# S4 and feed-forward tower: the next norm moved beside the feed-forward, its scaling on ScalarE, phases interleaved

## The chip, the cores and the metric

The kernel runs on one core of one Trainium2 chip. The metric is the device time of one execution in microseconds: median 3896.19 us of three runs (3892.29 to 3903.47). The changed stage is one of many in the kernel; all others stay as they are.

## The reference, cut to what matters

Input `x` is 32 sequences of 128 positions with 128 features each. Each of four layers applies two S4 sub-layers to the normed input (a long convolution by FFT, gelu, a linear map to 256, a gate), adds the input, and applies a gated feed-forward to a second norm. After the fourth layer the kernel adds the tower's output to the residual `h`, and two more norms follow.

```python
def _layer_norm(x, w, b):
    mu = jnp.mean(x, axis=-1, keepdims=True)
    var = jnp.var(x, axis=-1, keepdims=True)
    return (x - mu) * jax.lax.rsqrt(var + 1e-05) * w + b

def _s4_layer(u, logA_re, A_im, C_re, C_im, log_dt, D, ow, ob):
    ...
    y = jnp.fft.irfft(jnp.fft.rfft(u, n=n, axis=1) * jnp.fft.rfft(K.T, n=n, axis=0)[None], n=n, axis=1)[:, :Lq]
    y = jax.nn.gelu(y + u * D)
    z = y @ ow.T + ob
    a, g = jnp.split(z, 2, axis=-1)
    return a * jax.nn.sigmoid(g)
for i in range(DEPTH):                    # 4
    h = _layer_norm(x, ln1_w[i], ln1_b[i])
    for j in range(S4_DEPTH):             # 2
        h = _s4_layer(h, ...)
    x = h + x
    h = _layer_norm(x, ln2_w[i], ln2_b[i])
    z = h @ ff_w1[i].T + ff_b1[i]
    a, g = jnp.split(z, 2, axis=-1)
    x = a * jax.nn.silu(g) @ ff_w2[i].T + ff_b2[i] + x
```

## The kernel before, in words

The stage is `stage_l0_attn` (L538). `core.x` keeps the 4096 positions in SBUF for the whole stage as [128 positions, 32 sequences, 128 features], and `u`, of the same shape, holds what the S4 sub-layers read and write. Work goes in chunks of `G` = 4 sequences, a tile of 128 x 512, and there are `NCH` = 8 chunks. All matmuls are fp32, and each one, the transposes apart, is two instructions on TensorE.

There is no planner. Each engine has its own order, written out by hand, and semaphores tie the engines together. A layer first makes 16 S4 steps (`S4_STEPS`): steps 0 to 7 are the chunks of the first sub-layer, steps 8 to 15 those of the second. Then come 8 feed-forward chunks.

An S4 step is a pipeline over four engines. TensorE makes the forward transform of a chunk (`forward`, L656) into the PSUM tile `l0a_ps_a`. VectorE multiplies it with the kernel's spectrum, four products of 128 x 512 (`product`, L729). GpSimd makes a difference and a sum of them, the real and the imaginary half of the spectrum (`total`, L796 and L798). TensorE transforms back (`inverse`, L669), ScalarE applies gelu (L821), TensorE projects to 256 columns (`project`, L682), VectorE adds the bias (`add_bias`, L739), ScalarE makes the tanh (L828), and VectorE forms the gate and writes the chunk back to `u` (`gate`, L745). TensorE goes forward(i), inverse(i-1), project(i-2); VectorE goes product(i), gate(i-3), add_bias(i-2).

In the first sub-layer VectorE also makes the layer norm of the chunks to come. For two chunks ahead it takes the statistics (L484 to L492), for one chunk ahead it scales. GpSimd raises variance + eps to the power -1/2 (`rstd`, L496). `scale_affine` needs two passes of four instructions of 128 x 128: L511 subtracts the mean and multiplies by the norm's weight row, L517 multiplies by the reciprocal deviation and adds the bias row. At the end of a feed-forward only the norms of chunks 0 and 1 of the next layer are made (`begin`, L717).

The feed-forward takes, for a chunk, statistics and `rstd` as above (its own tiles, `l0a_ff...`), the scaling on VectorE (`scale`, L503) into `l0a_xn`, four transposes (L1015), a copy on ScalarE that applies the norm's weight and bias per row (`copy_t`, L982), four pairs of up-projections (L1032), silu (L994) and gate (L923) for each, the down-projection of 16 matmuls (L1044), and the residual add (L930). GpSimd adds the S4 result to `x` ahead of the statistics (`add_s4`, L874) and the output bias after the scaling (`add_b2`, L882). In the last layer the feed-forward also makes the two norms that follow the tower (`first` and `second`, in `follow`), over `core.h`.

Two loops carry the order: VectorE's first sub-layer,

```python
for i in range(1, NCH):
    if i + 1 < NCH:
        self.scale(dve, d, i + 1)
    if i + 2 < NCH:
        self.statistics(dve, d, i + 2)
    self.product(dve, d, i, i % 2)
    if i >= 3:
        self.gate(dve, d, i - 3, (i - 3) % 2)
    if i >= 2:
        self.add_bias(dve, d, i - 2, i % 2)
```

and TensorE's feed-forward chunk: up 0, up 1, transposes of the next chunk, down-projection of the chunk before, up 2, up 3.

## Time and profile before

| what | value |
|---|---|
| median of three runs | 3896.19 us (3892.29 to 3903.47) |
| span of the profiled execution (the only time recorded of it) | 3891.2 us |
| busy in that span: PE, DVE, ACT, POOL | 2502.3, 2173.5, 1038.4, 1716.4 us |
| the changed stage, first to last vector instruction | 341.94 to 1253.53 us |

PE is TensorE's matmuls, PEld its weight loads, DVE VectorE, ACT ScalarE, POOL GpSimd. The busy shares of the whole span mix stages with different limits, so the stage has to be read by itself, and within it the two S4 sub-layers and the feed-forward apart. A row of the timeline gives start, duration, engine, line, what is written from what, a count of instructions run together, and in brackets the idle time before it and what ended it. "PEq" is TensorE's sequencer.

### The profile page before, as it was taken

How to read it: one execution, taken by the hardware profiler on the slowest of the kernel's cores; microseconds unless marked ns; L12 is line 12 of the kernel's file. 1: busy time of each engine (PE TensorE's matmuls, PEld its weight loads, DVE VectorE, ACT ScalarE, POOL GpSimd, SP SyncE). 2: the span in 40 equal slices, each digit the busy share in tenths (PEclk: the TensorE clock that was granted, in tenths of full speed). 3: DMA queues.
4: the chain of work that ended last, by engine and by line, in shares of the span. 5: the costliest groups of instructions: out<-in, count | busy, mean ns of one | idle time of the engine just before them, and what ended most of it. 6: DMA issues, size and time to landing. Idle time of an engine off the chain costs nothing. (4 is left out here: it accounts for less than half of the span.)

```text
span 3891.2 us, 47664 instructions
## 1 busy us (share of the span) xinstructions
PE 2502.3 (64%) x13858; PEld 1923.2 (49%) x13868; DVE 2173.5 (56%) x6097; ACT 1038.4 (27%) x2054; POOL 1716.4 (44%) x1646
## 2 busy tenths in 40 slices
PE   0004888979796981299545982668514388477994
PEld 0002656555564761199323772646413366356993
DVE  8996758586766776011587862267624586400114
ACT  0000221312121540255232532334211111233552
POOL 3552424233343431555333424457456643374552
PEclk9996999989998995599766985889755698798997
DMA  9401000000000000377200003400014410115776
GB/s 127 99 0 42 1 9 0 1 9 1 9 0 5 1 3 11 98 210 214 76 2 6 1 3 95 142 4 1 4 36 133 127 29 2 35 53 179 225 224 168
DMA packets 246261, 231.96 MB, mean 60 GB/s; under 512 B 45337, under 2 KB 212671, under 8 KB 245824
## 3 DMA queue, kind: packets, MB, share of 16 engines
q1 hardware_dynamic: 218496, 187.74, 19.0%
q0 software_dynamic: 23360, 39.95, 3.1%
q10 hardware_dynamic: 4224, 2.10, 0.2%
q8 instruction: 85, 1.39, 0.1%
q14 instruction: 96, 0.79, 0.1%
HBM read 170.96 MB, written 66.81 MB: 61 GB/s over the span
## 5 line engine op out<-in xcount | busy, mean ns | idle before, releaser
L1032 PE MATMUL l0a_ps_a<-l0a_xt,l0a_w 128*128 128x512 f32 x512 | 236.3, 607 | 4.6 <-DVE l0a_mid L923 4.6
L669 PEld LDWEIGHTS l0a_ps_t<-l0a_dft,l0a_spec 128*128 128x128 f32 x1024 | 138.2, 216 | 118.3 <-POOL l0a_spec L798 107.3
L669 PE MATMUL l0a_ps_t<-l0a_dft,l0a_spec 128*128 128x128 f32 x1024 | 150.1, 307 | 71.8 <-POOL l0a_spec L798 71.2
L457 PE MATMUL s4k_ps_t<-ident,s4k_ker 128*128 128x128 f32 x8 | 2.8, 388 | 286.8 <-DVE s4k_ker L429 284.3
L2081 POOL DMA_INDIRECT returned<-l3f_ex_yout,l3f_ex_back x158 | 155.3, 983 | 65.6 <-issue 65.1
L656 PE MATMUL l0a_ps_a<-l_u,l0a_dft 128*128 128x512 f32 (+1 forms) x256 | 132.4, 643 | 65.6 <-DVE l_u L517 65.6
L1853 POOL DMA_INDIRECT slots_in<-l3f_sh_staged,l3f_to x128 | 124.3, 971 | 113.7 <-DVE l3f_sh_staged L1844 77.4
L2012 DVE TENSOR_SCALAR l3f_ex_back<-l3f_ex_xin 128x2 int32<-128x2 f32 x79 | 13.4, 169 | 282.9 <-PE l3f_ex_ps_o L1962 250.5
L729 DVE TENSOR_TENSOR l0a_prods<-l0a_ps_a,s_kf 128x512 f32<-128x512 f32 x256 | 158.9, 683 | 18.5 <-PE l0a_ps_a L656 16.4
L796 POOL TENSOR_TENSOR l0a_spec<-l0a_prods 128x512 f32<-128x512 f32 x64 | 97.2, 1518 | 150.0 <-DVE l0a_prods L729 145.4
L1962 PEld LDWEIGHTS l3f_ex_ps_o<-l3f_ex_weights,l3f_ex_mid 128*128 128x128 f32 x1264 | 153.4, 192 | 4.2
L1032 PEld LDWEIGHTS l0a_ps_a<-l0a_xt,l0a_w 128*128 128x128 f32 x512 | 93.5, 193 | 122.2 <-issue 102.1
L1962 PE MATMUL l3f_ex_ps_o<-l3f_ex_weights,l3f_ex_mid 128*128 128x128 f32 x1264 | 153.8, 275 | 0.0
L923 DVE SCALAR_TENSOR_TENSOR l0a_mid<-l0a_ps_a,l0a_ff_b,l0a_sg 128x512 f32<-128x512 f32 x128 | 95.9, 750 | 103.1 <-ACT l0a_sg L994 103.0
L1995 ACT ACTIVATE l3f_ex_mid<-l3f_ex_ps_u,l3f_ex_weights 128x256 f32<-128x256 f32 x316 | 124.0, 475 | 107.8 <-PE l3f_ex_ps_u L1952 87.3
L1952 PE MATMUL l3f_ex_ps_u<-l3f_ex_xt,l3f_ex_weights 128*128 128x256 f32 x632 | 150.7, 382 | 0.0
L994 ACT ACTIVATE l0a_sg<-l0a_ps_a,l0a_ff_b 128x512 f32<-128x512 f32 x128 | 87.5, 687 | 236.3 <-PE l0a_ps_a L1032 236.2
L2081 POOL DMA_INDIRECT returned<-l0f_ex_yout,l0f_ex_back x128 | 126.0, 984 | 53.3 <-issue 52.8
L457 PEld LDWEIGHTS s4k_ps_t<-ident,s4k_ker 128*128 128x128 f32 x8 | 1.3, 172 | 288.7 <-issue 156.8
L2012 DVE TENSOR_SCALAR l0f_ex_back<-l0f_ex_xin 128x2 int32<-128x2 f32 x64 | 11.1, 173 | 236.0 <-PE l0f_ex_ps_o L1962 236.0
L682 PE MATMUL l0a_ps_o<-l0a_out_w,l0a_gel 128*128 (+1 forms) x512 | 126.5, 391 | 3.9 <-DVE l0a_z L739 3.9
L1044 PEld LDWEIGHTS l0a_ps_o<-l0a_w,l0a_mid 128*128 128x128 f32 x1024 | 121.7, 197 | 8.8 <-issue 4.9
(648 smaller groups left out, 7412.7 us busy)
## 6 DMA issues: line engine op xcount, KB each, us to landing
l3f_ex_weights<-in_L_ffn_packed_dram SPq DMA_DIRECT2D x79, 514.0 KB
l0f_ex_weights<-in_L_ffn_packed_dram SPq DMA_DIRECT2D x64, 514.0 KB
l1f_ex_weights<-in_L_ffn_packed_dram SPq DMA_DIRECT2D x23, 514.0 KB
slots_in<-zero SPq DMA_DIRECT2D x1, 10191.0 KB, 95.8
l3f_ex_xin<-slots_in SPq DMA_DIRECT2D x79, 129.0 KB
l0f_ex_xin<-slots_in SPq DMA_DIRECT2D x64, 129.0 KB
returned<-zero SPq DMA_DIRECT2D x1, 8192.0 KB, 118.3
l3f_co_y<-returned SPq DMA_DIRECT2D x32, 256.0 KB
```

The costliest lines, as they stand in the source:

```text
L656: last = nc.tensor.matmul(self.ps_ri[:, k, m, :], self.dft[:, table, :], flat(chunk(self.u, i & (NCH - 1))), start=True, stop=True)
L669: last = nc.tensor.matmul(self.ps_y[:, k, P * g:P * g + P], self.spec[:, k, m, g, :], self.dft[:, table, :], start=(m == 0), stop=(m == 1))
L682: last = nc.tensor.matmul(self.ps_z[:, g // 2, 2 * P * (g % 2):2 * P * (g % 2) + 2 * P], self.gel[:, k, g, :], self.out_w[:, bass.ds(layer ...
L729: last = self.nc.vector.tensor_tensor(self.prods[:, k, n, :, :], self.ps_ri[:, k, m, :].rearrange("p (g n) -> p g n", n=P), part(c), ALU.mult)
L796: nc.gpsimd.tensor_tensor(self.spec[:, k, 0, :, :], self.prods[:, k, 0, :, :], self.prods[:, k, 1, :, :], ALU.subtract)
L1032: last = nc.tensor.matmul(self.ps_u[:, t, part, :], self.w1[:, col:col + P], self.xt[:, i % 2, :], start=True, stop=True)
L1044: last = nc.tensor.matmul(self.ps_o[:, i % 2, P * g:P * g + P], self.mid[:, i % 2, m, P * g:P * g + P], self.w2[:, m, :], start=(m == 0), ...
L1853: self.nc.gpsimd.indirect_dma_start(self.core.slots_in, bass.IndirectOffsetOnAxis(self.r.to[:, b, k:k + 1], 0), self.staged[:, b % self.ST ...
L1952: last = nc.tensor.matmul(ps_u[:, k % 2, m // 2, BS * (m % 2):BS * (m % 2) + BS], w1s[:, k, P * m:P * m + P], xt[:, k % 2, :], start=True, ...
L1962: last = nc.tensor.matmul(ps_o[:, k % 2, P * t:P * t + P], mid[:, k % 2, m, P * t:P * t + P], w2s[:, k, m, :], start=(m == 0), stop=(m == ...
L1995: last = nc.scalar.activation(mid[:, k % 2, m, :], ps_u[:, k % 2, m // 2, BS * (m % 2):BS * (m % 2) + BS], func, bias=b1s[:, k, m:m + 1])
L2081: nc.gpsimd.indirect_dma_start(core.returned[0:last_row + 1, :], bass.IndirectOffsetOnAxis(back[:, k, t:t + 1], 0), yout[:, k, t, :], None ...
```

## The change

The four layers are written out as one order per engine (`l0_tensor`, `l0_scalar`, `l0_gpsimd`, `l0_vector`) over both phases, in place of a loop over layers with S4 first and feed-forward after. Within it:

- A norm (`SplitNorm`) no longer scales on VectorE. VectorE computes an offset, minus mean times reciprocal deviation (one 128 x 4 instruction), and ScalarE scales with four 128 x 128 instructions that take scale and offset as pointers. For S4, the weight and bias rows follow on GpSimd, two passes of 128 x 512 (`affine`, L908 and L910 of the changed kernel).
- The norm of the next layer's S4 chunks 0 to 5 is made during the feed-forward, one chunk behind the residuals; chunks 6 and 7 (`LATE`) in the first S4 steps. In the first layer it runs beside the S4 steps, as there is no feed-forward ahead.
- The feed-forward's norm of a chunk is made one chunk earlier than before: ScalarE scales chunk i+1 ahead of the first silu of chunk i, statistics run two chunks ahead.
- The spectrum is handed over in halves: product, total and inverse have one semaphore for the real and one for the imaginary half.
- At the border from S4 to feed-forward the last S4 steps are interleaved with the first up-projections on all engines.
- The last two norms (`first`, `second`) also scale on ScalarE, spread over the chunks of the last feed-forward.

```diff
-class Norm:
+class SplitNorm:
+    def rstd(self, pool, n):
+        pool.wait_ge(self.var_done, n + 1)
+        if n >= 2:
+            pool.wait_ge(self.applied, n - 1)
+        self.nc.gpsimd.tensor_tensor(self.rs[:, n % 2, :], self.ve[:, n % 2, :], self.core.neg_half[:, 0:G],
+                                     ALU.pow).then_inc(self.rstd_done, 1)
+    def offset(self, dve, n):
+        k = n % 2
+        dve.wait_ge(self.rstd_done, n + 1)
+        self.nc.vector.scalar_tensor_tensor(out=self.nb[:, k, :], in0=self.mv[:, k, :, 0], scalar=-1.0,
+                                            in1=self.rs[:, k, :], op0=ALU.mult, op1=ALU.mult).then_inc(self.offset_done, 1)
+    def apply(self, act, out, x, n):
+        k = n % 2
+        act.wait_ge(self.offset_done, n + 1)
+        for g in range(G):
+            last = self.nc.scalar.activation(out[:, g, :], x[:, g, :], ACT.Identity, bias=self.nb[:, k, g:g + 1],
+                                             scale=self.rs[:, k, g:g + 1])
+        last.then_inc(self.applied, 1)
...
+    def affine(self, pool, d, c):
+        nc, n, uc = self.nc, NCH * d + c, chunk(self.u, c)
+        row = lambda k: self.norm_rows[:, k, d:d + 1, :].broadcast_to((P, G, P))
+        pool.wait_ge(self.norm.applied, n + 1)
+        nc.gpsimd.tensor_tensor(uc, uc, row(0), ALU.mult).then_inc(self.weighted, 1)
+        pool.wait_ge(self.weighted, n + 1)
+        nc.gpsimd.tensor_tensor(uc, uc, row(1), ALU.add).then_inc(self.normed, 1)
...
     def product(self, dve, d, i):
+        for half, pairs in enumerate((((0, 0), (1, 1)), ((0, 1), (1, 2)))):
+            if n >= 2:
+                dve.wait_ge(self.spec_done[half], n - 1)
...
+            last.then_inc(self.prod_done[half], 1)
...
+def l0_scalar(act, s4, ff):
...
+        for i in range(NCH):
+            if i and i + 1 < NCH:
+                ff.apply_norm(act, d, i + 1)
+            ff.silu(act, d, i, 0)
+            if i == 0:
+                s4.tanh(act, d, N - 1)
+            ff.silu(act, d, i, 1)
+            if i + 1 < NCH:
+                ff.copy_t(act, d, i + 1)
+            if d + 1 < DEPTH and i >= 2:
+                s4.apply_norm(act, d + 1, i - 2)
+            if d + 1 == DEPTH and i >= 3:
+                ff.apply_first(act, i - 3)
+            ff.silu(act, d, i, 2)
+            ff.silu(act, d, i, 3)
...
+def l0_vector(dve, s4, ff):
...
+        for i in range(1, NCH):
+            ff.gate(dve, d, i, 0)
+            if i + 2 < NCH:
+                ff.statistics(dve, d, i + 2)
+            ff.gate(dve, d, i, 1)
+            if d + 1 < DEPTH and i >= 2:
+                s4.offset(dve, d + 1, i - 2)
...
+            ff.residual(dve, d, i - 1)
+            ff.gate(dve, d, i, 2)
+            if i + 2 < NCH:
+                ff.offset(dve, d, i + 2)
...
+            ff.gate(dve, d, i, 3)
+            if d + 1 < DEPTH:
+                s4.statistics(dve, d + 1, i - 1)
```

The order on VectorE, in a step of the first sub-layer of the second layer. Before (L729 product, L745 gate, L739 bias, L511 and L517 scaling, L484 to L492 statistics):

```order
L729 TENSOR_TENSOR l0a_prods<-l0a_ps_a,s_kf 128x512 x4
L745 SCALAR_TENSOR_TENSOR l_u<-l0a_th,l0a_z 128x512
L739 TENSOR_TENSOR l0a_z<-l0a_ps_o,l0a_out_b 128x1024
L511 SCALAR_TENSOR_TENSOR l_u<-x,l0a_s4mv,l0a_norm_rows 128x128 x4
L517 SCALAR_TENSOR_TENSOR l_u<-l_u,l0a_s4rs,l0a_norm_rows 128x128 x4
L484 BN_STATS l0a_s4stats<-x 128x6 x4
L487 MEMSET l0a_s4turn 128x1
L489 BN_AGGR l0a_s4mv<-l0a_s4stats 128x2 x4
L492 TENSOR_SCALAR l0a_s4ve<-l0a_s4mv 128x4
```

In the changed kernel, steps 3 to 5 of the same sub-layer (L920 product, L558 offset, L961 gate, L946 bias):

```order
L920 TENSOR_TENSOR l0a_prods<-l0a_ps_a,s_kf 128x512 x4
L558 SCALAR_TENSOR_TENSOR l0a_s4nb<-l0a_s4mv,l0a_s4rs 128x4
L961 SCALAR_TENSOR_TENSOR l_u<-l0a_th,l0a_z 128x512
L946 TENSOR_TENSOR l0a_z<-l0a_ps_o,l0a_out_b 128x1024
L920 TENSOR_TENSOR l0a_prods<-l0a_ps_a,s_kf 128x512 x4
L961 SCALAR_TENSOR_TENSOR l_u<-l0a_th,l0a_z 128x512
L946 TENSOR_TENSOR l0a_z<-l0a_ps_o,l0a_out_b 128x1024
```

The scaling passes are gone, and from the fifth step on the statistics too; one short offset stands between product and gate of step 3.

ScalarE at the border from S4 to feed-forward of the first layer. Before (L982 copy of the transposed chunk, L828 tanh, L994 silu):

```order
L982 ACTIVATE l0a_xt<-l0a_ps_t,l0a_norm_cols 128x512
L828 ACTIVATE l0a_th<-l0a_z 128x512
L994 ACT_TABLE_LOAD
L994 ACTIVATE l0a_sg<-l0a_ps_a,l0a_ff_b 128x512 x2
L982 ACTIVATE l0a_xt<-l0a_ps_t,l0a_norm_cols 128x512
L994 ACTIVATE l0a_sg<-l0a_ps_a,l0a_ff_b 128x512 x4
```

In the changed kernel (L1037 copy, L938 gelu, L955 tanh, L565 scaling, L1060 silu):

```order
L1037 ACTIVATE l0a_xt<-l0a_ps_t,l0a_norm_cols 128x512
L938 ACTIVATE l0a_gel<-l0a_ps_t 128x512
L955 ACTIVATE l0a_th<-l0a_z 128x512
L565 ACTIVATE l0a_xn<-x,l0a_ffnb,l0a_ffrs 128x128 x4
L1060 ACT_TABLE_LOAD
L1060 ACTIVATE l0a_sg<-l0a_ps_a,l0a_ff_b 128x512
L955 ACTIVATE l0a_th<-l0a_z 128x512
L1060 ACTIVATE l0a_sg<-l0a_ps_a,l0a_ff_b 128x512
L1037 ACTIVATE l0a_xt<-l0a_ps_t,l0a_norm_cols 128x512
L1060 ACTIVATE l0a_sg<-l0a_ps_a,l0a_ff_b 128x512 x2
```

The last gelu and two tanhs now stand behind the first copy, one of them between the first two silus; the scaling of chunk 1 stands ahead of the first silu. There is one table load in either order, ahead of the first silu.

GpSimd in the middle of a feed-forward of the first three layers. Before (L496 power, L882 output bias, L874 adds the S4 result):

```order
L496 TENSOR_TENSOR l0a_ffrs<-l0a_ffve,neg_half 128x4
L882 TENSOR_TENSOR x<-x,l0a_ff_b 128x512
L874 TENSOR_TENSOR x<-x,l_u 128x512
```

In the changed kernel, one chunk (L908 and L910 the rows of the S4 norm, L552 powers, L1016 output bias):

```order
L908 TENSOR_TENSOR l_u<-l_u,l0a_norm_rows 128x512
L910 TENSOR_TENSOR l_u<-l_u,l0a_norm_rows 128x512
L552 TENSOR_TENSOR l0a_ffrs<-l0a_ffve,neg_half 128x4
L1016 TENSOR_TENSOR x<-x,l0a_ff_b 128x512
L552 TENSOR_TENSOR l0a_s4rs<-l0a_s4ve,neg_half 128x4
```

The S4 result is added earlier, during the last S4 steps and ahead of the feed-forward's first chunk; two passes and a second power take its place.

## Rows read from the trace of the kernel before

**Rows 1.** The page: its first line.

```profile
span 3891.2 us, 47664 instructions
```

**Rows 2.** Timeline of VectorE, first and last of the stage: start, duration, engine, work.

```profile
341.94 0.87 DVE L484 BATCH_NORM_STATS2 l0a_s4stats<-x 128x6 f32<-128x128 f32 x4 [0.54 <-PEq L567]
...
1251.17 2.36 DVE L503 TENSOR_SCALAR l_u<-x,l0a_secondmv,l0a_secondrs 128x128 f32<-128x128 f32 x8
```

**Rows 3.** Windows: stretch, its length, busy PE, PEld, DVE, ACT, POOL; PEclk, DMA.

```profile
597.90:624.50 26.60, 18.13 (x86) 13.60 (x85) 26.33 (x66) 3.68 (x6) 11.67 (x9) 0.94 0.00 1
636.20:670.20 34.00, 32.00 (x166) 23.39 (x165) 25.86 (x37) 6.79 (x12) 16.76 (x12) 1.00 0.00 0
502.60:551.20 48.60, 45.11 (x209) 27.28 (x208) 22.61 (x66) 14.12 (x21) 10.51 (x9) 1.00 0.00 1
```

**Rows 4.** Timeline of VectorE, one step of the first sub-layer, layer 2.

```profile
597.99 2.48 DVE L729 TENSOR_TENSOR l0a_prods<-l0a_ps_a,s_kf 128x512 f32<-128x512 f32 x4
...
602.12 2.24 DVE L511 SCALAR_TENSOR_TENSOR l_u<-x,l0a_s4mv,l0a_norm_rows 128x128 f32<-128x128 f32 x4
...
605.45 0.86 DVE L484 BATCH_NORM_STATS2 l0a_s4stats<-x 128x6 f32<-128x128 f32 x4
...
606.85 2.48 DVE L729 TENSOR_TENSOR l0a_prods<-l0a_ps_a,s_kf 128x512 f32<-128x512 f32 x4
```

**Rows 5.** Timeline of TensorE, second sub-layer of layer 2.

```profile
645.39 1.88 PE L656 MATMUL l0a_ps_a<-l_u,l0a_dft 128*128 x4
647.11 2.00 PE L669 MATMUL l0a_ps_t<-l0a_dft,l0a_spec 128*128 128x128 f32 x16
648.95 1.89 PE L682 MATMUL l0a_ps_o<-l0a_out_w,l0a_gel 128*128 x8
650.67 1.88 PE L656 MATMUL l0a_ps_a<-l_u,l0a_dft 128*128 x4
653.22 2.05 PE L669 MATMUL l0a_ps_t<-l0a_dft,l0a_spec 128*128 128x128 f32 x16 [0.67 <-POOL l0a_spec L798]
```

**Rows 6.** Timeline of TensorE, one feed-forward chunk of layer 1.

```profile
506.38 0.66 PE L1015 MATMUL l0a_ps_t<-ident,l0a_xn 128*128 128x128 f32 x4 [0.88 <-DVE l0a_xn L503]
506.88 3.74 PE L1044 MATMUL l0a_ps_o<-l0a_w,l0a_mid 128*128 128x128 f32 x32
510.45 7.21 PE L1032 MATMUL l0a_ps_a<-l0a_xt,l0a_w 128*128 128x512 f32 x16
518.53 0.66 PE L1015 MATMUL l0a_ps_t<-ident,l0a_xn 128*128 128x128 f32 x4 [0.87 <-DVE l0a_xn L503]
```

**Rows 7.** Timeline of TensorE, marks: projection 13, third transposes of layers 1 and 4.

```profile
455.40 1.89 PE L682 MATMUL l0a_ps_o<-l0a_out_w,l0a_gel 128*128 x8
...
482.09 0.66 PE L1015 MATMUL l0a_ps_t<-ident,l0a_xn 128*128 128x128 f32 x4 [0.87 <-DVE l0a_xn L503]
...
1144.46 0.65 PE L1015 MATMUL l0a_ps_t<-ident,l0a_xn 128*128 128x128 f32 x4 [0.87 <-DVE l0a_xn L503]
```

**Rows 8.** Lines by form: work, count; busy us, mean ns of one; idle before it.

```profile
L994 ACT ACTIVATE l0a_sg<-l0a_ps_a,l0a_ff_b 128x512 f32<-128x512 f32 x128 | 87.5, 687 | 236.3 <-PE l0a_ps_a L1032 236.2
L882 POOL TENSOR_TENSOR x<-x,l0a_ff_b 128x512 f32<-128x512 f32 x32 | 40.6, 1268 | 25.6 <-DVE l0a_xn L503 25.6
L496 POOL TENSOR_TENSOR l0a_s4rs<-l0a_s4ve,neg_half 128x4 f32<-128x4 f32 x32 | 32.5, 1016 | 168.4 <-DVE l0a_s4ve L492 168.4
L982 ACT ACTIVATE l0a_xt<-l0a_ps_t,l0a_norm_cols 128x512 f32<-128x512 f32 x32 | 24.8, 776 | 29.0 <-PE l0a_ps_t L1015 29.0
L2627 ACT ACTIVATE l1s_ohalf<-l1s_ps_o,l1a_tie_up 128x128 f32<-128x128 f32 x32 | 11.9, 370 | 49.6 <-PE l1s_ps_o L2579 47.3 <-DVE l1s_obig L2669 2.3
L994 ACT ACT_TABLE_LOAD x4 | 5.1, 1283 | 0.1
```

**Rows 9.** Source view of L745 (min/median/max ns), and lines view of L240.

```profile
L745 DVE SCALAR_TENSOR_TENSOR l_u<-l0a_th,l0a_z x64: 675/682/1822, 379.8 to 1130.4; 128x512 f32<-128x512 f32 x40, 128x512 f32 x24
...
L240 DVE TENSOR_TENSOR s4k_tmp<-s4k_coef,s4k_zb 128x512 f32<-128x512 f32 x64 | 102.7, 1677 | 0.2
```

More of the change, by code:

```diff
@@ new lines, in product @@
+    def product(self, dve, d, i):
+        n, k, layer = S4_STEPS * d + i, i % 2, i // NCH + 2 * d
+        dve.wait_ge(self.dft_done, n + 1)
+        part = lambda m: self.kf[:, m, layer:layer + 1, :].broadcast_to((P, G, P))
+        for half, pairs in enumerate((((0, 0), (1, 1)), ((0, 1), (1, 2)))):
+            if n >= 2:
+                dve.wait_ge(self.spec_done[half], n - 1)
+            for j, (m, c) in enumerate(pairs):
+                last = self.nc.vector.tensor_tensor(self.prods[:, k, 2 * half + j, :, :],
+                                                    self.ps_ri[:, k, m, :].rearrange("p (g n) -> p g n", n=P), part(c), ALU.mult)
+            last.then_inc(self.prod_done[half], 1)
@@ new lines, in copy_t, with up @@
+    def copy_t(self, act, d, i):
+        n = NCH * d + i
+        act.wait_ge(self.tr_done, n + 1)
+        if n >= 2:
+            act.wait_ge(self.up_done, 4 * (n - 1))
+        self.nc.scalar.activation(self.xt[:, i % 2, :], self.ps_t[:, i % 2, :], ACT.Identity,
+                                  bias=self.norm_cols[:, 1, d:d + 1],
+                                  scale=self.norm_cols[:, 0, d:d + 1]).then_inc(self.xt_done, 1)
+    def up(self, pe, d, i, m):
+        n, t = NCH * d + i, m % 2
+        if m == 0:
+            pe.wait_ge(self.xt_done, n + 1)
+        if 4 * n + m >= 2:
+            pe.wait_ge(self.mid_done, 4 * n + m - 1)
+        if i == 0 and m < 2:
+            pe.wait_ge(self.s4.prod_done[1], S4_STEPS * (d + 1) - 1 + m)
+        for part in range(2):
+            col = P * (4 * part + m)
+            last = self.nc.tensor.matmul(self.ps_u[:, t, part, :], self.w1[:, col:col + P], self.xt[:, i % 2, :],
+                                         start=True, stop=True)
+        last.then_inc(self.up_done, 1)
@@ new lines, in down @@
+    def down(self, pe, d, i):
+        n = NCH * d + i
+        pe.wait_ge(self.mid_done, 4 * n + 4)
+        if n >= 2:
+            pe.wait_ge(self.res_done, n - 1)
+        if i == 0:
+            pe.wait_ge(self.s4.z_done, S4_STEPS * (d + 1))
+        for g in range(G):
+            for m in range(4):
+                last = self.nc.tensor.matmul(self.ps_o[:, i % 2, P * g:P * g + P],
+                                             self.mid[:, i % 2, m, P * g:P * g + P], self.w2[:, m, :],
+                                             start=(m == 0), stop=(m == 3))
+        last.then_inc(self.down_done, 1)
```

646 lines of the change are left out of this document (310 added, 336 removed).

## The prediction, made before the changed kernel was run

> **What bounds the kernel now.** I read the page first, for the span [rows 1], then the trace between the first and the last vector instruction of the changed stage [rows 2]: 341.94 to 1253.53 us, 911.6 us or 23% of the span. Nothing outside it is touched, so the work is to find what a step of this stage costs now and what stays when the change has moved the norms. Three stretches of the windows view [rows 3] show three different limits. In the first sub-layer VectorE is busy for 26.3 of 26.6 us (three steps); in the second TensorE is, for 32.0 of 34.0 us (six steps); in the feed-forward TensorE again, for 45.1 of 48.6 us (four chunks).
>
> First sub-layer: VectorE's timeline over one step [rows 4] has no idle entry. Product, gate and bias take from 597.99 to 602.12, the two scaling passes to 605.45, the next statistics to 606.85, where the next product starts: 8.86 us a step, 4.73 of them for the norm. TensorE is busy for only 18.1 of the 26.6 us [rows 3]. Second sub-layer, the same TensorE work without the norm [rows 5]: forward 1.72, inverse 1.84, projection 1.72, so 5.28 us from one forward to the next; every second step adds a wait of 0.67 us for GpSimd's spectrum. Feed-forward [rows 6]: transposes 0.50, down-projection 3.57, four pairs of up-projections 7.21, together 11.28 us, and 0.87 us of waiting for the scaled chunk: 12.15 us a chunk.
>
> From the third group of transposes of the first layer to that of the fourth [rows 7] there are 662.4 us, so 220.8 us a layer. TensorE's work is 16 x 5.28 + 8 x 11.28 = 174.7. The excess of 46.1 can be placed: 8 steps x 3.58 (28.6), 4 waits of 0.67 (2.7), 7 of 0.87 (6.1), and the border from S4 to feed-forward. There, from the projection of step 13 (455.40 + 1.72) to the third transposes (482.09), 25.0 us pass [rows 7] for 17.1 us of work (two transposes, one inverse, two projections, six up-projections): 7.9. That is 45.3 of 46.1.
>
> **The change, part by part.** *Norm off VectorE.* Per S4 chunk VectorE loses both scaling passes and gains one 128x4 instruction; statistics move, for three layers, into the feed-forward. TensorE is late next, with 5.28 us a step, since VectorE's own step falls to 602.12 - 597.99 = 4.1 us plus any wait. Gain 28.6 us a layer.
>
> *Where it goes.* ScalarE scales a chunk with four 128x128 instructions. None with scale and bias pointers is in this stage; the nearest are a 128x128 one of 370 ns and a 128x512 one of 776 ns with both pointers [rows 8]. So a chunk costs between 1.5 and 3.1 us; I take 1.6, by the row of equal size. A feed-forward chunk then asks of ScalarE 4 x 0.69 + 0.78 + 2 x 1.6 = 6.7 of 11.28 us (9.7 by the dear end): hidden. Queued behind each scaling is the next silu. Those behind which it stands are silu 0, whose gate is needed only after transposes and down-projection (4.1 us later), and silu 2, which waits for the down-projection anyway. GpSimd gains two 128x512 passes of 1.27 us per S4 chunk [rows 8], so 2.5 + two powers 2.0 + bias add 1.3 = 5.8 of 11.28 us: hidden, where the feed-forward covers it.
>
> *Feed-forward.* The scaled chunk is made a chunk early, so 0.87 x 7 = 6.1 us a layer should go.
>
> *Spectrum in halves.* In the second sub-layer GpSimd starts after two of four products, 1.2 us earlier. The wait of 0.67 should close: 2.7 us a layer.
>
> *Border from S4 to feed-forward.* ScalarE's scaling of chunk 1 (1.6) and the table load (1.28, [rows 8]) now stand ahead of silu 0, and the last tanh ahead of silu 1. Counted from the end of projection 13: bias 14 ends at 5.5, tanh 14 at 6.2, scaling at 8.0, table at 9.3, silu 0 at 10.0; on VectorE gate 0, S4 gate 14 and bias 15 follow to 12.5; tanh 15, silu 1 and gate 1 to 14.7. TensorE would have reached up-projection 3 at 11.5 and starts it 3.3 us late; 0.6 more is lost behind the chunk-2 norm. I take 3.9 of today's 7.9 us; ends 0 and 7.9. A rule of the Trainium skill speaks against this order: "ScalarE: Activation LUTs", What ACT_TABLE_LOAD costs, gives some 2.66 us for every switch of table set and advises to finish one set before the next; silu, tanh, silu would be two more switches a layer, by estimate 21 us over the stage. The instruction order printed ahead has one load at this place and none ahead of the tanh or the second silu, so I add nothing.
>
> *Border from feed-forward to S4.* Chunks 0 to 5 are ready before the first forward, the products fit behind the down-projection: 0, with 2.0 us a layer as an allowance for waits I do not see (three layers).
>
> *First layer.* No feed-forward covers its norm. GpSimd's step is then four 128x512 passes at 1.23, a power 1.0, and some 0.5 of waits: 6.45 us. The first spectrum starts 11.5 us after 341.94 (statistics twice 1.4, power 1.0, scaling 1.6, two passes 2.5, forward 1.9, half a product, hand-overs), five steps at 6.45, one at 5.5, nine at 5.33 lead to 97.2 us for the last; its forward ended 1.5 earlier, projection 13 follows 3.6 later, and 21.0 - 0.5 to the third transposes: 119.8 us against 140.15 (482.09 - 341.94).
>
> *Sum.* First layer 140.2 - 119.8 = 20.4. Three layers at 174.7 + 3.9 + 2.0 = 180.6: 662.4 - 541.8 = 120.6. End: 1253.53 - 1144.46 = 109.1 now; then the rest of the chunks (90.2 - 11.8 = 78.4), allowance 2.0, and the last two norms in three rounds of statistics 1.4, power 1.0, offset 0.2 and scaling 1.6, with 1.7 for the residual and GpSimd's add = 14.3: 94.7, gain 14.4. Together 155.4 us, so a span of 3735.8. The median of the runs lies 5.0 us above the profiled span; taken from it: **3741 us**.
>
> **The rivals.** *A, the shared port (0.12).* A gate reads two SBUF tensors and has been seen at 1822 ns against 682 [rows 9], and the first scaling pass of rows 4 took 2.24 instead of 1.14, both while GpSimd ran one instruction. If the gate now waits for two of them each step, VectorE's step is 4.1 + 2.2 + 0.2 = 6.5 us, 1.2 over TensorE, in 59 steps: +71, 3812 us. Against it: when both engines always had work, a VectorE instruction took 1677 ns and not more [rows 9], so they took turns. The Trainium skill, "SBUF — State Buffer", SBUF: two separate sides, calls the pair of ports an exclusive lock held for the whole instruction; by that rule the gate is blocked outright, which is this rival's case if GpSimd goes twice, and no cost if once.
>
> *B, feed-forward keeps its 12.15 us (0.15).* The scaling delays silus 0 and 1 so far that TensorE waits as today: +27, 3768 us.
>
> *C, the norm is not ahead at the borders between layers (0.08).* GpSimd's passes for chunk 0 or 1 come late, and the first forwards wait some 10 us, about the norm of two chunks (2 x 4.73) as now on the path: 3 x 10, 3771 us.
>
> *D, slower (0.03).* VectorE's queue now holds offsets that wait for GpSimd's power, which is queued behind two passes waiting for ScalarE's scaling, queued behind a silu that waits for TensorE, which waits for a gate behind the offset. If the power of a chunk comes later than its gate 2 the ring runs once per chunk: two passes, two powers, a bias add, 5.8 us in series: 31 x 5.8 = +180, 3921 us. I count 4.5 us of slack before this decides.
>
> **How the numbers follow.** The forecast holds 0.62: with no stall at the border and no allowance it gives 3741 - 16 - 8 - 5 (first layer at TensorE's pace) or some 3710, with the border as today 3757. B and C together reach 3798. The range 3708 to 3800 leaves out A and D, 0.15. A difference under 0.3% (12 us) can't be told from none: faster by more 0.96 (forecast, A, B, C, less a little), within it 0.01, slower 0.03. TensorE's clock is taken at its upper level of 2.4 GHz throughout, as the granted 1.00 in the second and third stretch shows; the first has 0.94 with its waits [rows 3].
>
> **What would show it.** Right: first-sub-layer forwards of layers 2 to 4 5.3 us apart, transposes 11.3 apart, no wait for `s4` norms at a layer's start, 180 us a layer, VectorE idle in every step. Wrong at A: gates of 2 us or more and VectorE without gaps; at B: transposes 12 us apart, silu late behind scaling; at C: forwards waiting for GpSimd's second pass; at D: gates waiting behind offsets for GpSimd's power. A step over 6 us in layers 2 to 4, or a stage of over 830 us, would break the forecast.

## The result, and the profile after

The changed kernel took 3744.32 us (median of 4 runs, 3743.02 to 3753.48) against 3894.24 us before: a ratio of 0.9618, 95% interval 0.96 to 0.9635. The forecast was 3741 us, range 3708 to 3800. The page of the profiled execution begins:

```profile
span 3742.1 us, 46981 instructions
## 1 busy us (share of the span) xinstructions
PE 2456.5 (66%) x13868; PEld 1904.5 (51%) x13868; DVE 2067.4 (55%) x5729; ACT 1156.2 (31%) x2374; POOL 1798.6 (48%) x1710
```

The stage itself, first row of VectorE and last row of ScalarE in their timelines:

```profile
340.86 0.87 DVE L538 BATCH_NORM_STATS2 l0a_s4stats<-x 128x6 f32<-128x128 f32 x4 [0.54 <-PEq L599]
...
1099.66 1.65 ACT L565 ACTIVATE l_u<-x,l0a_secondnb,l0a_secondrs 128x128 f32<-128x128 f32 x4 [1.31 <-DVE l0a_secondnb L558]
```

So 760.45 us where it had 911.59 [rows 2]: 151.1 less; the spans differ by 149.1. The rest of the kernel, which no edit touches, differs by up to 14 us between executions (span less stage: 2979.6 before, 2981.7 after, 2973.9 to 2987.9 in the twelve experiments), so everything below is read within the stage.

Granted clock and busy time in two stretches of the second layer, S4 and feed-forward (columns as in [rows 3], which they answer):

```profile
555.00:620.00 65.00, 64.07 (x339) 49.19 (x338) 56.38 (x85) 16.27 (x28) 43.88 (x32) 1.00 0.00 1
646.00:712.00 66.00, 66.00 (x312) 41.28 (x311) 39.40 (x151) 35.84 (x71) 27.53 (x24) 1.00 0.00 1
```

TensorE is busy without a gap in the feed-forward, and with one gap in S4. VectorE, which had hardly any idle time in the first sub-layer, is now idle for 8.6 of the 65 us. TensorE's timeline over a step of the first sub-layer (it answers [rows 4, 5]), the one wait within the S4 steps of the layer, and a feed-forward chunk ([rows 6]):

```profile
559.91 1.88 PE L860 MATMUL l0a_ps_a<-l_u,l0a_dft 128*128 128x512 f32 x4
561.62 1.95 PE L873 MATMUL l0a_ps_t<-l0a_dft,l0a_spec 128*128 128x128 f32 x16
563.41 1.89 PE L886 MATMUL l0a_ps_o<-l0a_out_w,l0a_gel 128*128 128x256 f32 x8
565.14 1.88 PE L860 MATMUL l0a_ps_a<-l_u,l0a_dft 128*128 128x512 f32 x4
...
570.37 1.88 PE L860 MATMUL l0a_ps_a<-l_u,l0a_dft 128*128 128x512 f32 x4
573.17 2.30 PE L873 MATMUL l0a_ps_t<-l0a_dft,l0a_spec 128*128 128x128 f32 x16 [0.92 <-POOL l0a_spec L930]
...
577.03 1.88 PE L860 MATMUL l0a_ps_a<-l_u,l0a_dft 128*128 128x512 f32 x4
...
657.30 0.60 PE L1028 MATMUL l0a_ps_t<-ident,l0a_xn 128*128 128x128 f32 x4
657.73 3.74 PE L1081 MATMUL l0a_ps_o<-l0a_w,l0a_mid 128*128 128x128 f32 x32
661.31 7.21 PE L1051 MATMUL l0a_ps_a<-l0a_xt,l0a_w 128*128 128x512 f32 x16
668.36 0.60 PE L1028 MATMUL l0a_ps_t<-ident,l0a_xn 128*128 128x128 f32 x4
```

A step takes 5.23 us (565.14 - 559.91) in both sub-layers, a chunk 11.06 us (668.36 - 657.30). The step with the wait takes 6.66 us (577.03 - 570.37): the forecast had named a step over 6 us in layers 2 to 4 as a sign against itself, and there is one such step a layer, which costs 1.4 us. Most of what is left stands at the border from S4 to feed-forward, four waits that all layers show alike:

```profile
628.06 1.88 PE L1051 MATMUL l0a_ps_a<-l0a_xt,l0a_w 128*128 128x512 f32 x4
630.93 1.97 PE L886 MATMUL l0a_ps_o<-l0a_out_w,l0a_gel 128*128 128x256 f32 x8 [1.00 <-DVE l0a_z L946]
...
635.83 1.98 PE L1051 MATMUL l0a_ps_a<-l0a_xt,l0a_w 128*128 128x512 f32 x4 [0.77 <-DVE l0a_mid L1068]
639.58 3.70 PE L1051 MATMUL l0a_ps_a<-l0a_xt,l0a_w 128*128 128x512 f32 x8 [1.77 <-DVE l0a_mid L1068]
644.42 1.98 PE L1051 MATMUL l0a_ps_a<-l0a_xt,l0a_w 128*128 128x512 f32 x4 [1.14 <-DVE l0a_mid L1068]
646.24 0.60 PE L1028 MATMUL l0a_ps_t<-ident,l0a_xn 128*128 128x128 f32 x4
```

and in the first layer, where GpSimd waits for ScalarE's scaling (L565), which starts only when the tanh ahead of it in ScalarE's queue is done. The first row is ScalarE's tanh, the second its scaling, the third GpSimd's first pass, the fourth VectorE's offset, which starts 0.03 us behind that pass and ends with it, the fifth the forward that waits for GpSimd's second pass:

```profile
385.03 0.63 ACT L955 ACTIVATE l0a_th<-l0a_z 128x512 f32<-128x512 f32 x1 [5.14 <-DVE l0a_z L946]
385.57 1.63 ACT L565 ACTIVATE l_u<-x,l0a_s4nb,l0a_s4rs 128x128 f32<-128x128 f32 x4
...
387.28 1.26 POOL L908 TENSOR_TENSOR l_u<-l_u,l0a_norm_rows 128x512 f32<-128x512 f32 x1 [1.31 <-ACT l_u L565]
387.31 1.25 DVE L558 SCALAR_TENSOR_TENSOR l0a_s4nb<-l0a_s4mv,l0a_s4rs 128x4 f32<-128x4 f32 x1
...
390.34 3.27 PE L860 MATMUL l0a_ps_a<-l_u,l0a_dft 128*128 128x512 f32 x4 [2.40 <-POOL l_u L910]
```

### The profile page after: what moved, and what is told of

The parts are those of the page before. It is cut to its first block and busy times, and to the rows that moved or that the text cites. A ratio compares the mean times of both kernels' runs of the same rounds, so it can differ in the third digit from the quotient of the medians.

```text
span 3742.1 us, 46981 instructions
## 1 busy us (share of the span) xinstructions
PE 2456.5 (66%) x13868; PEld 1904.5 (51%) x13868; DVE 2067.4 (55%) x5729; ACT 1156.2 (31%) x2374; POOL 1798.6 (48%) x1710
## 5 line engine op out<-in xcount | busy, mean ns | idle before, releaser
L930 POOL TENSOR_TENSOR l0a_spec<-l0a_prods 128x512 f32<-128x512 f32 x128 | 182.0, 1444 | 72.4 <-DVE l0a_prods L920 72.0
L920 DVE TENSOR_TENSOR l0a_prods<-l0a_ps_a,s_kf 128x512 f32<-128x512 f32 x256 | 158.6, 683 | 35.8 <-PE l0a_ps_a L860 35.8
L860 PE MATMUL l0a_ps_a<-l_u,l0a_dft 128*128 128x512 f32 x256 | 125.8, 618 | 57.3 <-POOL l_u L910 57.3
L873 PEld LDWEIGHTS l0a_ps_t<-l0a_dft,l0a_spec 128*128 128x128 f32 x1024 | 124.9, 193 | 35.6 <-issue 32.7
L873 PE MATMUL l0a_ps_t<-l0a_dft,l0a_spec 128*128 128x128 f32 x1024 | 128.3, 277 | 3.3 <-POOL l0a_spec L930 3.0
L2050 ACT ACTIVATE l0f_ex_mid<-l0f_ex_ps_u,l0f_ex_weights 128x256 f32<-128x256 f32 x256 | 100.3, 474 | 86.6 <-PE l0f_ex_ps_u L2007 70.2
L2017 PEld LDWEIGHTS l0f_ex_ps_o<-l0f_ex_weights,l0f_ex_mid 128*128 128x128 f32 x1024 | 124.3, 192 | 3.4
L2017 PE MATMUL l0f_ex_ps_o<-l0f_ex_weights,l0f_ex_mid 128*128 128x128 f32 x1024 | 124.6, 275 | 0.0
```

The costliest lines, as they stand in the source:

```text
L860: last = nc.tensor.matmul(self.ps_ri[:, k, m, :], self.dft[:, table, :], flat(chunk(self.u, i % NCH)), start=True, stop=True)
L873: last = nc.tensor.matmul(self.ps_y[:, k, P * g:P * g + P], self.spec[:, k, m, g, :], self.dft[:, table, :], start=(m == 0 and g == 0), st ...
L920: last = self.nc.vector.tensor_tensor(self.prods[:, k, 2 * half + j, :, :], self.ps_ri[:, k, m, :].rearrange("p (g n) -> p g n", n=P), par ...
L930: nc.gpsimd.tensor_tensor(self.spec[:, k, half, :, :], self.prods[:, k, 2 * half, :, :], self.prods[:, k, 2 * half + 1, :, :], op).then_in ...
L2017: last = nc.tensor.matmul(ps_o[:, k % 2, P * t:P * t + P], mid[:, k % 2, m, P * t:P * t + P], w2s[:, k, m, :], start=(m == 0), stop=(m == ...
L2050: last = nc.scalar.activation(mid[:, k % 2, m, :], ps_u[:, k % 2, m // 2, BS * (m % 2):BS * (m % 2) + BS], func, bias=b1s[:, k, m:m + 1])
```

## The experiments

Each is the changed kernel with an edit, read from the trace of one execution. The table gives the stage in three parts, by the start of the third transposes of a layer as in [rows 7]: from the stage's start to those of layer 1, a layer (mean of three), and from those of layer 4 to the end.

| kernel | first | a layer | end | stage |
|---|---|---|---|---|
| before | 140.15 | 220.79 | 109.07 | 911.59 |
| forecast | 119.8 | 180.6 | 94.7 | 756.2 |
| changed kernel | 125.71 | 179.66 | 95.75 | 760.45 |
| spectrum whole | 129.06 | 187.93 | 95.75 | 788.61 |
| feed-forward scaling late | 123.07 | 183.72 | 99.34 | 773.58 |
| norm in S4 steps | 125.67 | 188.02 | 95.74 | 785.46 |
| S4 scaling on VectorE | 125.67 | 178.92 | 95.76 | 758.18 |
| all scaling on VectorE | 129.17 | 183.53 | 94.83 | 774.59 |
| scaling twice | 133.72 | 186.82 | 112.03 | 806.21 |
| border apart | 124.76 | 180.71 | 95.77 | 762.66 |
| first layer's order | 119.03 | 179.66 | 95.76 | 753.78 |
| border's order | 117.73 | 174.13 | 95.75 | 735.86 |
| end's order | 121.76 | 179.67 | 91.51 | 752.27 |
| all three | 113.92 | 174.12 | 91.52 | 727.81 |
| all three, S4 scaling on VectorE | 113.29 | 173.39 | 91.51 | 724.97 |

Layers of one and the same order agree within 0.02 us (179.66 to 179.67 in the changed kernel and in two runs whose edits lie outside them). The first part has a spread of its own: with the same order to the third transposes it is 121.76 to 125.71. The first forwards run at the lower level of TensorE's clock for a longer or shorter time; from 341 to 366 us the granted clock is 0.68 in the changed kernel and 0.78 in the one with another end. So differences up to 4 us there prove nothing.

**Spectrum whole.**

```diff
 def total(self, pool, d, i):
+    pool.wait_ge(self.prod_done[1], n + 1)
     for half, op in enumerate((ALU.subtract, ALU.add)):
-        pool.wait_ge(self.prod_done[half], n + 1)
 def inverse(self, pe, d, i):
+    pe.wait_ge(self.spec_done[1], n + 1)
     for m, table in enumerate((INV_COS, INV_SIN)):
-        pe.wait_ge(self.spec_done[m], n + 1)
```

> The changed kernel with the spectrum handed over whole again: GpSimd starts its difference only after all four products, TensorE its inverse only after both halves. My step for the halves: before, the inverse waited 0.67 us at every second step; both sub-layers now run at TensorE's pace, so the wait should come back in 32 of 64 steps, 32 x 0.67 = 21 us, and the stage grows from 760.5 us (340.86 to 1101.31) to about 781. Rival (slack): with the norm gone from VectorE the products come early enough by themselves and the stage stays within 3 us of 760.

Measured: 8.3 us a layer, 28 in all (3.4 of them in the first part). The wait is there, mostly at every second step as expected, but it is 0.39 in the second sub-layer, 0.46 to 2.15 behind GpSimd's passes for chunks 5 to 7, and 1.19 where GpSimd adds the S4 result. TensorE's timeline:

```profile
580.63 2.02 PE L873 MATMUL l0a_ps_t<-l0a_dft,l0a_spec 128*128 128x128 f32 x16 [2.15 <-POOL l0a_spec L930]
...
591.72 2.02 PE L873 MATMUL l0a_ps_t<-l0a_dft,l0a_spec 128*128 128x128 f32 x16 [0.39 <-POOL l0a_spec L930]
```

So the halves are worth more than the 2.7 us a layer that I gave them: they are also the cover of GpSimd's new passes.

**Feed-forward scaling late.**

```diff
-            if i and i + 1 < NCH:
-                ff.apply_norm(act, d, i + 1)
             ff.silu(act, d, i, 0)
+            if i and i + 1 < NCH:
+                ff.apply_norm(act, d, i + 1)
```

> The changed kernel with ScalarE's scaling of feed-forward chunk i+1 moved from ahead of the first silu of chunk i to behind it, where VectorE's scaling stood. My step for the feed-forward: the transposes then wait again, 0.69 (silu) + 1.65 (scaling) + about 0.3 of hand-overs - 1.72 (second up-projections) = 0.9 us, in 6 chunks of 4 layers: +22 us, stage about 782, transposes 12.0 us apart. Rival (the lead of a chunk is not what removed the wait, ScalarE is fast enough anyway): transposes stay 11.1 apart and the stage within 3 us of 760.

Chunks are 11.87 us apart (684.37 - 672.50 below), the transposes wait 0.6, and a layer grows by 4.1, the end by 3.6: 13 us in all, where I expected 22. The lead of a chunk did remove the wait; it is worth 0.8 us in five intervals, not 0.9 in six.

```profile
672.50 0.66 PE L1028 MATMUL l0a_ps_t<-ident,l0a_xn 128*128 128x128 f32 x4 [0.60 <-ACT l0a_xn L565]
...
684.37 0.65 PE L1028 MATMUL l0a_ps_t<-ident,l0a_xn 128*128 128x128 f32 x4 [0.59 <-ACT l0a_xn L565]
```

**Norm in S4 steps, on the new engines.**

```diff
-            if d == 0 and i + 2 < NCH:
+            if i + 2 < NCH:
                 s4.apply_norm(act, d, i + 2)
...
-            if d + 1 < DEPTH and i >= 2:
+            if d + 1 < DEPTH and 2 <= i < 4:
                 s4.apply_norm(act, d + 1, i - 2)
```

and the same for offset, statistics, power and rows.

> New engines, old place: scaling on ScalarE and GpSimd as in the change, but chunks 2 to 7 of the next layer's S4 norm made again in the S4 steps (as the first layer does), only chunks 0 and 1 during the feed-forward. My theory is that place and engine are both needed, since GpSimd then has four passes and a power a step: the six steps should go at 6.3 to 7.8 us in place of 5.23, with about 4 us until the third forward: 10 to 14 us a layer, three layers: +30 to +42, stage 790 to 802. Rival (taking the scaling off VectorE was enough): stage within 5 us of 760.

8.4 us a layer, 25 in all: less than expected, but far from nothing. The forwards wait for GpSimd's second pass; the longest step of layer 2 is 8.20 us (578.87 - 570.67), part of it a lower clock (a forward of 2.77 us for 1.98):

```profile
570.67 2.77 PE L844 MATMUL l0a_ps_a<-l_u,l0a_dft 128*128 128x512 f32 x4 [2.00 <-POOL l_u L894]
...
578.87 1.98 PE L844 MATMUL l0a_ps_a<-l_u,l0a_dft 128*128 128x512 f32 x4 [1.04 <-POOL l_u L894]
```

**S4 scaling on VectorE, in the new place** (layers 2 to 4).

```diff
-                s4.offset(dve, d + 1, i - 2)
+                s4.scale(dve, d + 1, i - 2)
...
-                s4.apply_norm(act, d + 1, i - 2)
...
-                s4.affine(pool, d + 1, i - 3)
```

`scale` holds the two passes of before, L511 and L517.

> Old engine, new place: the S4 norms of layers 2 to 4 are scaled by VectorE in two passes (as before the change), at the places where the change has the offset, so chunks 0 to 5 during the feed-forward. VectorE then has per chunk 4 gates 3.0, residual 0.7, two statistics 2.8, scaling 3.4 to 4.5: 9.9 to 11.0 of 11.06 us. My theory (the place gives most of the gain): gate 2 stands behind the scaling, which the transposes and the down-projection (4.0 us) cover nearly: +0.5 us in 18 chunks, +9, stage 765 to 775. Rival (it is the engine): VectorE becomes the bound of the feed-forward, +3.4 us in 18 chunks, +61, stage about 820.

Neither: 0.74 us a layer less than the changed kernel. Chunks stay at 11.06 us, and the wait of 0.92 us for GpSimd's spectrum is gone with GpSimd's passes. For the S4 norm the new place is enough, and the move to ScalarE and GpSimd cost a little.

**All scaling on VectorE**: the feed-forward's too, in place of its offset.

```diff
 def offset(self, dve, d, i):
-        self.norm.offset(dve, NCH * d + i)
...
+            last = self.nc.vector.tensor_scalar(self.xn[:, k, g, :], x[:, g, :], norm.mv[:, k, g, 0:1],
+                                                norm.rs[:, k, g:g + 1], ALU.subtract, ALU.mult)
```

> New place, old engine for both norms: as the run with the S4 scaling on VectorE, and the feed-forward's scaling on VectorE too, at the place of its offset, a chunk ahead; only the last two norms and the first layer's S4 norm stay on ScalarE. Per chunk VectorE then has gates 3.0, residual 0.7, two statistics 2.8, S4 scaling 3.4, feed-forward scaling 1.15: 11.05 us of a chunk of 11.06, and GpSimd blocks some of it. My theory (the engine matters only where VectorE fills up): the 18 chunks with both norms grow by 0.3 to 1.0 us: +5 to +18, stage 763 to 776. Rival (the place is all): within 3 us of 758, where the run with only the S4 scaling on VectorE stands.

4.6 us a layer more than the run before it, 16.4 in all: the size that I expected, but not where. The chunks stay at 11.06 us even with VectorE busy for 41.01 of 44.23 us (first row below; then the run with only the S4 scaling on VectorE, the changed kernel, and the run with scaling twice, each in its own windows view over four chunks of the second layer):

```profile
664.14:708.37 44.23, 44.23 (x210) 27.62 (x208) 41.01 (x149) 13.67 (x20) 13.05 (x13) 1.00 0.00 1
```

```profile
656.02:700.24 44.22, 44.22 (x209) 27.60 (x208) 37.59 (x137) 19.34 (x36) 13.06 (x13) 1.00 0.00 1
```

```profile
657.30:701.53 44.23, 44.23 (x210) 27.61 (x209) 28.00 (x109) 25.93 (x52) 20.52 (x19) 1.00 0.00 1
```

```profile
672.19:718.65 46.46, 44.53 (x209) 27.75 (x210) 25.77 (x108) 37.45 (x85) 20.82 (x20) 1.00 0.00 1
```

The time is lost at the border, where GpSimd works at the same time (two adds in a row, 2.48 us from 632.43): VectorE's scaling takes 2.94 us there and 1.11 within the feed-forward. From the start of projection 13 to the third transposes of layer 2 (the window below) TensorE needs 27.61 us, busy for 21.15 at a granted clock of 0.94; the run before it needs 23.87, busy for 19.18 at 1.00. So some 2 us of the loss are the clock's.

```profile
625.43:653.04 27.61, 21.15 (x72) 12.07 (x73) 20.59 (x54) 9.24 (x14) 14.18 (x12) 0.94 0.00 1
```

```profile
632.56 2.94 DVE L1008 TENSOR_SCALAR l0a_xn<-x,l0a_ffmv,l0a_ffrs 128x128 f32<-128x128 f32 x4 [0.98 <-POOL l0a_ffrs L552]
...
671.46 1.11 DVE L1008 TENSOR_SCALAR l0a_xn<-x,l0a_ffmv,l0a_ffrs 128x128 f32<-128x128 f32 x4
```

**Scaling twice on ScalarE.**

```diff
 def apply(self, act, out, x, n):
...
+        for g in range(G):
+            self.nc.scalar.activation(self.spare[:, k, g, :], x[:, g, :], ACT.Identity, ...
         for g in range(G):
```

> The changed kernel with every scaling on ScalarE done twice, the first time into a spare tile, so that its result comes 1.63 us later everywhere. ScalarE then has 4 x 0.68 + 0.77 + 2 x 3.26 = 10.0 of 11.06 us in a feed-forward chunk. My theory (the scaling is hidden with room to spare in the feed-forward, and is on the path only at the border, in the first layer and at the end): chunks stay within 0.3 us of 11.06, the border grows by 1.6 to 3.3 a layer (+10), the first layer by 6, the end by 7: stage 775 to 790 in place of 760.5. Rival B (the scaling delays the silus and ScalarE sets the chunk): chunks of 12 us or more, another +28, stage over 805.

In layers 1 to 3 chunks of 11.6 us: between the two. With ScalarE busy for 37.45 of 46.46 us (last of the four windows above) the first up-projections of a chunk wait 0.48 us for a gate of the chunk before. In the last layer, where ScalarE also scales for the two last norms, rival B's case occurs: two chunks take 14.5 and 16.2 us, since their transposes wait 2.85 and 3.31 us for ScalarE's scaling. The end grows by 16.3 us where I expected 7, and with it the stage, 806.2 us, comes out in the rival's range, not in mine. The longer wait, and the last row of the stage:

```profile
1100.69 0.66 PE L1032 MATMUL l0a_ps_t<-ident,l0a_xn 128*128 128x128 f32 x4 [3.31 <-ACT l0a_xn L569]
...
1145.65 1.63 ACT L569 ACTIVATE l_u<-x,l0a_secondnb,l0a_secondrs 128x128 f32<-128x128 f32 x4
```

So a scaling that cost as much as the dear end of my estimate (3.1 us, [rows 8]) would not have been free. One at 1.63 is free in layers 1 to 3; in the last layer the transposes of the changed kernel wait 0.24 us for it twice.

**Border apart.**

```diff
-        ff.transpose(pe, d, 0)
         s4.inverse(pe, d, N - 1)
         s4.project(pe, d, N - 2)
+        ff.transpose(pe, d, 0)
+        s4.project(pe, d, N - 1)
...
         ff.up(pe, d, 0, 0)
-        s4.project(pe, d, N - 1)
```

and ScalarE's and VectorE's order with it.

> The changed kernel with the border from S4 to feed-forward in the order of before: the last projection, bias, tanh and gate of S4 ahead of the first up-projections, silu and gate. My step for the border: the interleaving took the loss there from 7.9 to 3.9 us by forecast (its four waits sum to 4.7 in the changed kernel), so +3.2 a layer: stage +13, about 773. Rival (the waits there are a chain of latencies that the order doesn't shorten): within 3 us of 760.

Only 1.1 us a layer. The windows from the start of projection 13 to the third transposes of layer 1, in the kernel before, this run, the changed kernel (there layer 1 too), and the run with the border's order that follows (layer 2):

```profile
455.40:482.09 26.69, 20.89 (x75) 11.84 (x73) 18.18 (x56) 9.83 (x14) 13.14 (x10) 0.94 0.00 0
```

```profile
439.30:464.90 25.60, 20.94 (x74) 12.12 (x73) 14.50 (x36) 12.57 (x23) 12.67 (x10) 0.93 0.00 1
```

```profile
442.70:466.57 23.87, 19.19 (x75) 11.42 (x74) 15.06 (x36) 12.43 (x23) 12.62 (x10) 1.00 0.00 1
```

```profile
613.62:631.94 18.32, 18.32 (x74) 11.39 (x73) 13.93 (x36) 12.52 (x24) 12.67 (x10) 1.00 0.00 1
```

Length less busy TensorE is 4.66 us with the border apart and 4.68 in the changed kernel: the interleaving removed no wait. What it saved there is 1.75 us of slower matmuls, since the granted clock is 0.93 in the one and 1.00 in the other. In layer 2 TensorE even waits less with the border apart (24.60 - 20.79 = 3.81 us), and loses 1.60 by its clock, again 0.93: 0.7 us in all.

**First layer's order.**

```diff
-            if d == 0 and i + 2 < NCH:
-                s4.apply_norm(act, d, i + 2)
             s4.gelu(act, d, i)
+            if d == 0 and i + 3 < NCH:
+                s4.apply_norm(act, d, i + 3)
             if i:
                 s4.tanh(act, d, i - 1)
```

> The changed kernel with one move in the first layer: ScalarE scales chunk i+3 ahead of the tanh of step i-1, in place of behind it. The first layer came out 5.9 us longer than my sum, with steps of 7.8 us where GpSimd's own work is 6.45. My theory is that these steps are a ring: scaling behind tanh behind bias behind a gate that GpSimd blocks, and GpSimd then waiting 1.3 to 2.3 us for the scaling. So three to four steps fall to 6.5 us: -4 to -6, stage 754.5 to 756.5. Rival (GpSimd's passes and the port are the bound there): within 1.5 us of 760.

The first part is 119.03 us: 6.7 less than in the changed kernel, 2.7 less than the shortest with the old order. By its steps it is 3 x 1.3 = 3.9. They take 6.5 us (378.68 - 372.18) in place of 7.8, and GpSimd works through them without a gap:

```profile
372.18 1.98 PE L861 MATMUL l0a_ps_a<-l_u,l0a_dft 128*128 128x512 f32 x4 [0.53 <-POOL l_u L911]
...
378.68 1.98 PE L861 MATMUL l0a_ps_a<-l_u,l0a_dft 128*128 128x512 f32 x4 [0.71 <-POOL l_u L911]
```

**Border's order.**

```diff
         s4.gelu(act, d, N - 1)
+        ff.warm_silu(act)
         s4.tanh(act, d, N - 2)
-        ff.apply_norm(act, d, 1)
...
         s4.gate(dve, d, N - 3)
+        s4.add_bias(dve, d, N - 2)
         ff.offset(dve, d, 1)
-        s4.add_bias(dve, d, N - 2)
+        s4.gate(dve, d, N - 2)
+        ff.gate(dve, d, 0, 0)
+        s4.add_bias(dve, d, N - 1)
         ff.statistics(dve, d, 2)
-        ff.gate(dve, d, 0, 0)
-        s4.gate(dve, d, N - 2)
-        s4.add_bias(dve, d, N - 1)
```

`warm_silu` is a silu of one column, and the table load comes with it; the scaling of chunk 1 now stands behind silu 0. GpSimd's power for chunk 2 goes ahead of its last add.

> The changed kernel with a new order at the border from S4 to feed-forward: a silu of one column behind the last gelu, so that the table load stands in ScalarE's idle time; silu 0 ahead of the scaling of chunk 1; VectorE's last bias but one ahead of the offset that waits for GpSimd, gate 0 ahead of the statistics; GpSimd's power for chunk 2 ahead of the last add. My theory is that the four waits there (1.00, 0.77, 1.77, 1.14 us) come from the order of the queues alone: all should go, -4.7 a layer, four layers: -19, stage about 741. Rival (the chain silu, gate, up-projection over two PSUM buffers sets it): at least 3 us of them stay, stage over 753.

All four waits are gone in all four layers (18.32 busy of 18.32 us in layer 2, last window under "Border apart"): 5.5 us a layer, 22 in all; 2.4 more lie in the first part, within its spread. The moves were made together, so which of them ended which wait is not shown. The gain is 0.9 a layer more than the waits of 4.7: TensorE's busy time fell too, from 19.19 to 18.32. In ScalarE's timeline the table load now stands in its idle time:

```profile
618.61 1.28 ACT L1060 ACT_TABLE_LOAD   x1
619.90 0.20 ACT L1060 ACTIVATE l0a_warm<-neg_half 128x1 f32<-128x1 f32 x1
...
621.29 0.67 ACT L1067 ACTIVATE l0a_sg<-l0a_ps_a,l0a_ff_b 128x512 f32<-128x512 f32 x1
```

**End's order**: the last two norms one chunk closer behind the residuals.

```diff
-                ff.apply_first(act, i - 3)
+                ff.apply_first(act, i - 2)
...
-                ff.apply_second(act, i - 4)
+                ff.apply_second(act, i - 3)
```

and the same for offsets, statistics, powers and the add to `h`.

> The changed kernel with the two last norms one chunk closer behind the residuals on all engines: after the last residual three rounds in place of four. My theory of the end (rounds of statistics, power, offset and scaling, 5.2 us each, set it): one round less, -5 us; from the last transposes to the end 34.4 us in place of 39.6, stage about 755. Rival (the last chunk's own chain sets it, or the norm's work in the last chunk now delays its gates): less than 2 us of gain.

The end is 4.2 us shorter. The rest of the 8.2 us lies in the first part, which the edit does not touch.

**All three, and all three with the S4 scaling on VectorE.** The edits above together.

> The changed kernel with three moves of order together: the first layer's scaling ahead of the tanh, the new border, and the end one round shorter. If the three are in different stretches of the chain that sets the end, their gains add: 24.6 + 4 to 7 + 5: stage 724 to 727, about 35 us under the changed kernel, a ratio to the kernel before of 0.952 to 0.954. Rival (they share slack): a stage over 732.

> The same three moves, and the S4 scaling of layers 2 to 4 on VectorE during the feed-forward, which took 2.3 us from the stage by itself (no wait for GpSimd's passes for chunk 7, 0.75 us a layer). If the moves leave VectorE its room in the feed-forward: 2 us less than the version without it. Rival (in the new order VectorE's gates at the border or in the last layers come late behind the two passes): no gain, or slower.

3713.78 us (3707.11 to 3718.53, 5 runs) and 3705.54 us (3702.88 to 3711.13, 5 runs) against 3892.38 us before on the same chip: ratios of 0.9537 (0.9523 to 0.9552) and 0.9524 (0.9511 to 0.9537). Both lie under the changed kernel's interval. The gains of the border, the first layer and the end add, since each stands in a column of its own in the table; the sum I expected was 1 us too low, probably because the spread of the first part was in two of its terms. That VectorE gains 0.7 us a layer again is in the table; the intervals of the two times overlap.

## Why the prediction was right

**What bounds the kernel.** The three limits read from [rows 3] held: without the norm both sub-layers go at one pace, TensorE's, and so does the feed-forward, 5.23 and 11.06 us for 5.28 and 11.28 forecast. A layer came out at 179.66 for 180.6, a difference made of smaller chunks and steps (8 x 0.2, 15 x 0.05) against a longer border, of which more below. Between the last transposes of layer 1 and the first of layer 2 TensorE lost 2.0 us beyond its work (102.24 us for 27.0 of feed-forward, first forwards and first inverse, and 14 x 5.23), the size of the allowance; 1.4 of it is the step of 6.66.

**Norm off VectorE: right in size, wrong in what it owes to the engine.** The 4.73 us of norm work went from VectorE's step, and the steps fell to TensorE's pace, as forecast. The experiments divide the cause. The new engines without the new place lose 8.4 us a layer, so by estimate they keep some 20 of the 28.6 forecast; the new place without the new engines loses nothing. The norm on VectorE in the S4 steps, with the rest of the change kept, was not run. I had priced ScalarE's and GpSimd's parts as hidden, and in layers 2 to 4 they are, but for 0.7 us a layer of GpSimd's; I had not asked whether VectorE had room for the same work in the feed-forward. It had: 22.61 of 48.6 us busy [rows 3].

**Feed-forward a chunk ahead: right.** 4.1 us a layer on undoing, for 6.1 credited (the old wait was 0.87, that of ScalarE's later scaling 0.6, and in five chunks, not seven).

**Spectrum in halves: mis-sized.** 2.7 us a layer in the sum, 8.3 on undoing. The term was read from the second sub-layer of the kernel before, where GpSimd has only the spectrum to make; where its passes and adds stand between two spectra, a whole one comes up to 2.15 us late.

**Border: mis-sized by 1.1, and for another reason.** 3.9 us of loss forecast; by the same working it is 466.57 - 444.43 - 17.1 = 5.0. The late silu behind scaling and table load is there as walked through, in three of the waits, 3.7 us for the 3.3 and 0.6 of the forecast. But the excess of 7.9 before was no pure wait: of 26.69 us TensorE was busy for 20.89, at a granted clock of 0.94, where the changed kernel needs 19.19 at 1.00. 1.7 us were the clock's. And of the gain of 2.9 (7.9 less 5.0) the interleaving itself gives only the 0.7 to 1.7 us that are lost when it is undone; where the rest comes from was not tested. The Trainium skill ("ScalarE: Activation LUTs", Table sets: the hidden batching unit) says to batch activation calls by table set, and lists tanh in more than one set. The two further switches a layer that the forecast weighed did not come: there are 4 loads ahead of silu (the row below, from the lines view of ScalarE; before it read the same [rows 8]) and 4 ahead of gelu, of 1283 ns each, and none at the tanh between two silus.

```profile
L1060 ACT ACT_TABLE_LOAD x4 | 5.1, 1283 | 0.1
```

**First layer: failed.** 119.8 forecast, 125.71 measured. The step that failed is "GpSimd's step is then four 128x512 passes at 1.23, a power 1.0, and some 0.5 of waits: 6.45 us". Three of its steps are a ring, 7.8 us around: scaling behind tanh, tanh behind bias, bias behind VectorE instructions that GpSimd holds up, GpSimd behind scaling. VectorE has no gap in these steps either: each holds an offset of 1.25 us, held up by the late pass, and a gate of up to 1.78. With ScalarE's scaling moved the offset is down to 0.15 to 0.23, 1.1 of the 1.3 us that a step gained, while the gate is still held up, to 1.79. It is rival D's mechanism, which I had looked for in the feed-forward only. One move in ScalarE's queue opened it, and 6.5 us a step came out. The rest of the miss lies within the spread of the first forwards' clock.

**End: right** within 1.1 us, but partly by luck: the forecast counts three rounds after the last residual, and the changed kernel makes four. With three, as in the run with the end's order, the end is 91.5 us, 3.2 under the forecast. The errors of the parts (+5.9, -2.8 for three layers, +1.1) sum to 4.2 us of the stage; the forecast of 3741 was closer than its parts because some cancelled.

**The rivals.** A: the gate is held up, its median rose from 682 ns [rows 9] to 853, but never by two GpSimd passes: its longest is 1784, 1.1 us over the old median (source view of its line, min/median/max):

```profile
L961 DVE SCALAR_TENSOR_TENSOR l_u<-l0a_th,l0a_z x64: 677/853/1784, 374.3 to 998.8; 128x512 f32<-128x512 f32 x64
```

But VectorE is busy for 56.38 of 65 us of S4 in layer 2, so it cost nothing there. B: chunks of 11.06, no wait; it takes a scaling of twice the price to bring half a microsecond of it in layers 1 to 3, and its full case only in the last layer. C: the first forwards do not wait in layers 2 to 4. D: not in the feed-forward, see above.
